# Selective scan: the scan's input in two PSUM banks instead of the SBUF ring

### What is the reference?

```
def step(hst, inp):
    u_t, dt_t, B_t, C_t = inp
    dA = jnp.exp(dt_t[:, :, None] * A)
    hst = hst * dA + (dt_t * u_t)[:, :, None] * B_t[:, None, :]
    y = jnp.einsum('bdn,bn->bd', hst, C_t)
    return (hst, y)
h0 = jnp.zeros((B, D_INNER, D_STATE), dtype=u.dtype)
_, ys = jax.lax.scan(step, h0, xs)
y = jnp.swapaxes(ys, 0, 1) + u * D
y = y * jax.nn.silu(z)
return y @ out_w.T
```

### Which lines change?

`state_in` writes its product to banks 4 and 5 of PSUM, and the scan reads it there and writes the states to the SBUF ring. There is one such product, so `state_in` waits for the scan before it, and the wait for a free ring tile moves from `state_in` to the scan. B and C, which had two PSUM banks each, have one each. TensorE spreads their rows one unit ahead instead of two; the waits ahead of those matmuls then stand at the same place in its order as before.

```diff
-Y_BANK, B_BANK, C_BANK = (0, 6), 2, 4
+Y_BANK, B_BANK, C_BANK, IN_BANK = (0, 6), 2, 3, 4
...
+        def in_psum():
+            return mem.psum[:, IN_BANK * BANK:IN_BANK * BANK + W]
...
                 def spread_b(u):
-                    if u >= 2:
-                        pe.wait_ge(in_made, u - 1)
-                    nc.tensor.matmul(bank(mem, B_BANK + u % 2, T), ...
+                    if u >= 1:
+                        pe.wait_ge(in_made, u)
+                    nc.tensor.matmul(bank(mem, B_BANK, T), ...
...
                 def spread_c(u):
-                    if u >= 2:
-                        pe.wait_ge(c_kept, u - 1)
-                    nc.tensor.matmul(bank(mem, C_BANK + u % 2, T), ...
+                    if u >= 1:
+                        pe.wait_ge(c_kept, u)
+                    nc.tensor.matmul(bank(mem, C_BANK, T), ...
...
-                for u in range(2):
-                    spread_b(u)
-                    spread_c(u)
+                spread_b(0)
+                spread_c(0)
...
                 for u in range(UNITS):
-                    if u + 2 < UNITS:
-                        spread_b(u + 2)
+                    if u + 1 < UNITS:
+                        spread_b(u + 1)
...
-                    if u + 2 < UNITS:
-                        spread_c(u + 2)
+                    if u + 1 < UNITS:
+                        spread_c(u + 1)
                     if u > 0:
                         add_y(u - 1)
...
                     ve.wait_ge(b_made, u + 1)
+                    if u >= 1:
+                        ve.wait_ge(scanned, u)
+                    row = bank(mem, B_BANK, T).unsqueeze(1).broadcast_to([128, CH, T])
+                    nc.vector.tensor_tensor(chunks(in_psum()), chunks(mem.dtu[d]), row, ALU.mult).then_inc(in_made, 1)
+
+                def scan(u):
+                    ve.wait_ge(in_made, u + 1)
+                    ve.wait_ge(decayed, u + 1)
                     if u >= 4:
...
-                    row = bank(mem, B_BANK + u % 2, T).unsqueeze(1).broadcast_to([128, CH, T])
-                    nc.vector.tensor_tensor(chunks(mem.flow[u % 4]), chunks(mem.dtu[d]), row, ALU.mult).then_inc(in_made, 1)
-
-                def scan(u):
-                    ve.wait_ge(in_made, u + 1)
-                    ve.wait_ge(decayed, u + 1)
...
-                    nc.vector.tensor_tensor_scan(tile[:, order], mem.decay[u % 2][:, order], tile[:, order], 0.0,
+                    nc.vector.tensor_tensor_scan(tile[:, order], mem.decay[u % 2][:, order], in_psum()[:, order], 0.0,
                                                  ALU.mult, ALU.add).then_inc(scanned, 1)
```

More of the change, by code:

```diff
@@ L558, in spread_b @@
                     pe.wait_ge(split_ready, d + 1)
-                    if u >= 2:
-                        pe.wait_ge(in_made, u - 1)
-                    nc.tensor.matmul(bank(mem, B_BANK + u % 2, T), mem.pick[:, n:n + 1].broadcast_to([SPLIT, 128]), mem.split[d],
+                    if u >= 1:
+                        pe.wait_ge(in_made, u)
+                    nc.tensor.matmul(bank(mem, B_BANK, T), mem.pick[:, n:n + 1].broadcast_to([SPLIT, 128]), mem.split[d],
                                      start=True, stop=True).then_inc(b_made, 1)
@@ L566, in spread_c @@
                     d, n = divmod(u, NS)
-                    if u >= 2:
-                        pe.wait_ge(c_kept, u - 1)
-                    nc.tensor.matmul(bank(mem, C_BANK + u % 2, T), mem.pick[:, NS + n:NS + n + 1].broadcast_to([SPLIT, 128]), mem.split[d],
+                    if u >= 1:
+                        pe.wait_ge(c_kept, u)
+                    nc.tensor.matmul(bank(mem, C_BANK, T), mem.pick[:, NS + n:NS + n + 1].broadcast_to([SPLIT, 128]), mem.split[d],
                                      start=True, stop=True).then_inc(c_made, 1)
@@ L725, in keep_c @@
                         act.wait_ge(z_made, u - C_ROWS + 1)
-                    nc.scalar.activation(mem.c_row[u % C_ROWS], bank(mem, C_BANK + u % 2, T), ACT.Copy).then_inc(c_kept, 1)
+                    nc.scalar.activation(mem.c_row[u % C_ROWS], bank(mem, C_BANK, T), ACT.Copy).then_inc(c_kept, 1)
                 act.preload_act_table(ACT.Silu)
```

### What does the profiler show before the change?

The page is one execution under the profiler, slowest core; times in us unless marked ns, Lnnn a source line. Parts: engine busy times, 40 slices in busy tenths (PEclk is TensorE's granted clock), DMA queues, the critical chain, the costliest instruction groups (busy, mean ns, idle before and its releaser), DMA issues. The chain is left out here.

```text
span 405.0 us, 6083 instructions; the slowest of 8 cores (400.8 to 405.0 us)
## 1 busy us (share of the span) xinstructions
PE 309.5 (76%) x2459; PEld 180.1 (44%) x2459; DVE 239.1 (59%) x344; ACT 102.1 (25%) x233; POOL 129.7 (32%) x58
## 2 busy tenths in 40 slices
PE   1988787993865765566658899999999867798793
PEld 1834365782322322233325644445444434565562
DVE  6699985989999999999995722122122110110113
ACT  2000034776355544444440320000100000000001
POOL 1000611027489999999992200000000000000000
PEclk9999998997788999999999969999999996999999
DMA  7999003999992000120000668999999999999990
GB/s 191 317 330 215 16 2 102 307 326 338 350 340 105 1 1 2 21 96 0 0 2 0 213 255 318 313 324 342 343 349 345 338 348 346 340 318 328 348 328 25
DMA packets 12036, 86.89 MB, mean 215 GB/s; under 512 B 1580, under 2 KB 2332, under 8 KB 3368
## 3 DMA queue, kind: packets, MB, share of 16 engines
q1 hardware_dynamic: 12008, 86.50, 64.4%
HBM read 86.27 MB, written 0.22 MB: 214 GB/s over the span
## 5 line engine op out<-in xcount | busy, mean ns | idle before, releaser
L768 POOL TENSOR_TENSOR flow<-flow,c_row 128x864 f32<-128x864 f32 x31 | 104.4, 3397 | 9.5 <-DVE flow L876 9.5
L581 PE MATMUL psum<-flow,ident 128*128 128x432 f32 x128 | 59.5, 592 | 36.9 <-POOL flow L768 36.8
L876 DVE TENSOR_TENSOR_SCAN flow<-decay,flow 128x864 f32<-128x864 f32 x32 | 85.0, 2656 | 1.0
L718 ACT ACTIVATE decay<-dt,a_neg 128x280 f32<-128x280 f32 x96 | 43.6, 518 | 58.2 <-DVE flow L876 53.3
L1296 DVE TENSOR_TENSOR share<-psum,owner 128x288 f32<-128x288 f32 x16 | 7.3, 457 | 79.5 <-PE psum L1218 79.5
L581 PEld LDWEIGHTS psum<-flow,ident 128*128 128x128 f32 x128 | 23.4, 203 | 58.7 <-POOL flow L768 45.9
L1260 ACT ACTIVATE ys<-psum 128x192 f32<-128x192 f32 x16 | 5.3, 331 | 143.0 <-PE psum L1210 143.0
L1210 PE MATMUL psum<-early_slots,hidden 128*32 128x192 f32 x552 | 30.1, 345 | 12.3 <-DMA early_slots<-in_experts 9.8
L1164 PE MATMUL psum<-early_slots,xs 128*16 128x384 f32 x252 | 33.9, 521 | 0.4 <-PEq L966 0.4
L1282 DVE COPY up_out<-psum 128x384 f32<-128x384 f32 x16 | 8.9, 558 | 41.7 <-PE psum L1164 41.7
L869 DVE TENSOR_TENSOR flow<-dtu,psum 128x864 f32<-128x864 f32 x32 | 32.8, 1025 | 0.0
(11 more groups left out here) (196 smaller groups left out, 381.1 us busy)
## 6 DMA issues: line engine op xcount, KB each, us to landing
early_slots<-in_experts SPq DMA_DIRECT2D x42, 1152.0 KB, 27.4
late_slots<-in_experts SPq DMA_DIRECT2D x12, 1152.0 KB, 30.9
middle_slot<-in_experts SPq DMA_DIRECT2D x6, 1152.0 KB, 36.3
early_slots<-in_x_rest SPq DMA_DIRECT2D x4, 1512.0 KB, 20.4
w_slot<-in_experts SPq DMA_DIRECT2D x2, 1152.0 KB, 22.2
early_slots<-in_experts SPq DMA_DIRECT2D x2, 768.0 KB, 35.9
pack<-in_pack SPq DMA_DIRECT2D x1, 1201.5 KB
early_slots<-in_x_own SPq DMA_DIRECT2D x1, 864.0 KB, 8.1
```

The source lines that it names most:

```text
L581: last = nc.tensor.matmul(bank(mem, Y_BANK[d] + a, HALF), mem.ident, half(mem.flow[u % 4], a), start=u == 0, stop=n == NS - 1)
L718: last = nc.scalar.activation(images(chunk(mem.decay[u % 2], c))[:, :, live], images(chunk(mem.dt[d], c))[:, :, live], ACT.Exp, scale=mem. ...
L768: nc.gpsimd.tensor_tensor(chunks(mem.flow[u % 4]), chunks(mem.flow[u % 4]), mem.c_row[u % C_ROWS].unsqueeze(1).broadcast_to([128, CH, T]), ...
L876: nc.vector.tensor_tensor_scan(tile[:, order], mem.decay[u % 2][:, order], tile[:, order], 0.0, ALU.mult, ALU.add).then_inc(scanned, 1)
```

### How fast was the old version?

| what | value |
|---|---|
| median of 3 runs | 410.56 us (406.61 to 411.96) |
| profiled execution | 408.48 us, span of its slowest core 405.0 us |
| span busy: PE, DVE, POOL, ACT | 76%, 59%, 32%, 25% |
| the 32 units: first `state_in` starts, last scan ends | 95.78 us, 213.26 us |
| DVE busy of 40 us, from 130 to 170 us | 39.69 us |
| POOL busy of the same 40 us | 40.00 us |
| PE busy of the same 40 us, granted clock | 24.63 us, 1.00 |
| granted clock, 100 to 105 us | 0.50 |
| DMA, 100 to 120 us; 130 to 170 us | 337 to 358 GB/s; 1 GB/s |
| DMA in most slices behind 225 us | 9 tenths busy, 313 to 349 GB/s |

### Faster or slower?

The edit saved 4.5% of the run time.

The changed kernel takes 389.75 us (median of 4 runs, 389.15 to 393.41) against 408.89 us (median of 4 runs, 406.61 to 411.96) of the kernel before. The ratio is 0.9554, with a 95% interval of 0.9499 to 0.9609: it is faster by 4.5%. The slowest core's span falls from 405.0 to 386.5 us in the profiled executions.

What follows compares the result with a forecast made beforehand. VectorE's scan taking turns with GpSimd's z was held to bound the loop. With units of 2.95 us the loop falls 23 us, less the slow start about 21.5: 410.6 - 21.5 = 389 us, between 384 and 396.

Steps and rivals of the forecast that it cites:

- the turns: In the loop, VectorE instructions with two SBUF operands and GpSimd's alternate: z 1.8 plus scan 1.82, 3.62 us a unit.
- VectorE was busy in the profile and yet not limited by its own work: In the loop of 32 units VectorE is never idle, but scan rows of 2.64 us hold only about 1.8 of work.
- One unit of the loop: With the scan no longer waiting for z, each of 32 units was to cost VectorE 2.95 us.
- a multiply of 1.02: Input multiply in each unit, with one operand in PSUM: 1.02 us, as seen undisturbed beside z.
- a scan of 1.82: Scan's own time in each unit, read from z's end at 101.53 to the scan's end at 103.35: 1.82 us.
- 0.1 for waits: In each unit, two waits of VectorE on its own results, the multiply now waiting for the scan: about 0.1 us.
- the forecast 94.4: The whole loop of 32 units was to fall from 117.5 to 94.4 us, 23 us less.
- The slow start: At the loop's start, TensorE's low clock (100 to 105 us) makes y longer, which may cost 1 to 2 us.
- One PSUM bank each for the rows of B and C suffices: In the loop TensorE follows at full clock: y 1.72 us a unit, the two rows about 0.6, so single banks do.
- The loads behind the loop move forward with it: Weight loads after the loop wait for the mixer's end and saturate the DMA, so they move forward by about 21.5 us.
- The way to the other side: In the loop, a scan reading PSUM still alternates with z: unit stays 3.62 us, gains about 0.1 each, total 414 us.

### Why was the prediction right: the turns were read rightly, and the misses in size nearly cancelled?

**The main cause.** Before, the scan had two inputs in SBUF, and it and GpSimd's product z ran only by turns: each scan row showed 2.65 us, or 2.93 early in the loop, for a scan that takes 1.96 us when z is cut to 8 of its 864 columns. With its input in PSUM the scan has one SBUF input and runs beside z at 1.95 us. Two kernels that differ in nothing but the place of the scan's input (the product of dtu and B), SBUF or PSUM, took 414.81 and 390.5 us, 24.3 us apart. The change itself took the kernel from 408.89 to 389.75 us.

The Trainium skill, "SBUF — State Buffer", section "Who interferes with whom", states a rule for this: a VectorE instruction with two SBUF inputs contends with a GpSimd instruction that reads SBUF, and one with at most one SBUF input, outside the modes that use two ports, does not contend. The traces agree: beside z the scan with two SBUF inputs shows 2.65 to 2.93 us, and with one it shows 1.95 us while it overlaps by 0.90 us with a z of 2.02 us.

**VectorE was busy in the profile and yet not limited by its own work: right.** Before, it was busy 39.69 of 40 us in the middle of the loop (130 to 170 us), but the waiting for the turn lies inside the rows. Two rows gave it away: the multiply of two SBUF tiles took 2.75 us beside a GpSimd instruction, while the multiply with one PSUM operand took 1.02 us beside z.

**One unit of the loop, of which there are 32, falls to 2.95 us: too low.** The terms were a multiply of 1.02, a scan of 1.82 and 0.1 for waits; measured are 1.06, 1.95 and 0.14 (0.04 between multiply and scan, 0.10 between scan and multiply), together 3.155 us. The scan was the largest miss. It was taken from the end of z to the end of the scan, and 0.14 us of the scan were already done by then: with z cut to 8 columns a scan on two SBUF inputs shows 1.96. The wait of the multiply for the scan costs more than its gap: with z cut to 8 columns in the kernel before, where the next multiply overlaps the scan's end, a unit took 2.94 us. Two units hold a gate's multiply besides, 0.3 us each. In sum the loop took 101.5 us and not the forecast 94.4.

**The slow start, at TensorE's low clock, costs 1 to 2 us: wrong, it cost nothing.** At a granted clock of 0.50 (100 to 103 us) TensorE's sum into y took 3.25 us, but VectorE never waited for it; its multiplies began every 3.15 us from the first units on.

**What the sum lacked.** Behind the loop the last multiplies by C also have two SBUF inputs and stood behind the last z; without that, and with a shorter wait for TensorE, another 2.4 us went. So the span shrank by 16.0 + 2.4 = 18.4 us where 21.5 had been forecast. The forecast of 389 us still lies 0.75 us from the measured 389.75, because the base was too high as well as the saving: it was reckoned from 410.6 us, and the median of four runs of the kernel before is 408.89. The saving in time was 19.1 us, 2.4 less than forecast, and the base was 1.7 too high, so the two misses nearly cancelled. Within the saving, too, a loop forecast 7.1 us too short stood against the slow start that cost nothing (1.5 us) and the step behind the loop (2.4 us). That 389 came within 1 us is luck; that the kernel gains some 5% by the scan no longer waiting is not.

**One PSUM bank each for the rows of B and C suffices: right here, by virtue of the other half.** In the changed kernel VectorE never waits for B's row. With the banks cut alone, and the product left in the SBUF ring, the kernel took 416.67 us against 408.56, and its loop 125.9 us against 117.5. One wait of 1.76 us for B's row moved z back in step with the scan, where a unit costs 3.9 us instead of 3.62. So against a kernel with the same banks, the move to PSUM is worth 125.9 - 101.5 = 24.4 us in the loop, of which the change pays 8.4 back.

**The loads behind the loop move forward with it: right.** The late weights' first load was issued at 205.42 us instead of 224.06, and the end moved by as much as the loop and the step behind it had gained.

**The way to the other side**, a scan that still takes turns though it reads PSUM, would have ended at 414 us. The scan rows of 1.95 us rule it out. The kernel that does take turns in the new order, with the product in an SBUF tile, took 414.81 us, but not by that sum: its unit was 3.91 us and not 3.62 and 0.1.

### What carries over to other kernels?

If VectorE and GpSimd both seem full in the same stretch, look at which VectorE instructions have two SBUF inputs, and compare the same instruction with GpSimd busy and idle: the difference is waiting, not work. Moving one of the two inputs to PSUM (or GpSimd's work elsewhere) frees both engines, and it can pay for fewer buffers elsewhere. To cost such an instruction, take a row that ran undisturbed; the distance from the other engine's end to its own end is too short, here by 0.14 of 1.96 us.

### What did the runs show of the hardware beyond what was expected?

- Two engines that take turns can settle into two rhythms with the same work: 3.91 us a unit (input multiply, scan and z) when z starts as a scan ends, 3.62 us when z lags and starts while a scan is running. A single wait of 1.76 us tipped all later units from the one into the other, worth about 7 us. It did so on all eight cores of both kernels that had B in one bank and the product in SBUF.
- The turns cost GpSimd as well: its multiply of two SBUF tiles for the second direction shows 3.68 us beside the scans of the kernel before and 2.02 us beside those of the changed kernel.
- A scan over 864 fp32 columns takes the same from either memory: 1.96 us with both inputs in SBUF, 1.95 us with one in PSUM. The multiply that writes PSUM takes 1.06 us, the one that writes SBUF 1.02 to 1.05.
